# A fused attention and feed-forward block: the split of the row maxima moved to VectorE, operand rows laid 8 partitions apart, entry 0 laid out by transfers

**Profiler page.** The page is one execution under the profiler, slowest core; times in us unless marked ns, Lnnn a source line. Parts: engine busy times, 40 slices in busy tenths (PEclk is TensorE's granted clock), DMA queues, the critical chain, the costliest instruction groups (busy, mean ns, idle before and its releaser), DMA issues.

```text
span 313.3 us, 4297 instructions
## 1 busy us (share of the span) xinstructions
PE 194.4 (62%) x1469; PEld 85.7 (27%) x1469; DVE 138.0 (44%) x272; ACT 125.1 (40%) x175; POOL 118.2 (38%) x265
## 2 busy tenths in 40 slices
PE   1069968456378767674866576466855763977143
PEld 0033323112154242132322322123323221425022
DVE  5042554445147624743457156334681571243330
ACT  0032262855156753432357236123552462563021
POOL 4425383853004761134417711062133116052721
PEclk9995555779589975756599659695895597595775
DMA  4972012534200425500005055200000000000000
GB/s 121 329 271 34 2 47 52 72 75 97 35 4 0 59 38 76 95 10 2 0 5 67 12 94 80 39 19 2 2 8 12 2 2 17 5 4 15 17 17 17
DMA packets 15640, 14.50 MB, mean 46 GB/s; under 512 B 1890, under 2 KB 15092, under 8 KB 15604
## 3 DMA queue, kind: packets, MB, share of 16 engines
q1 hardware_dynamic: 12096, 10.70, 18.1%
q10 hardware_dynamic: 3524, 3.54, 3.5%
HBM read 5.65 MB, written 1.05 MB: 21 GB/s over the span
## 4 chain that ended last, share of the span: by engine, by line
PE 31%; POOL 18%; DVE 16%; issue 12%; ACTq 6%; DMA 5%; ACT 5%; SPq 4%; POOLq 1%; DVEq 0%
DVE nmx L757 9%; PE ps_exp L972 5%; DMA rows<-negm 5%; PE ps_max L964 4%; SPq L261 4%; PE ps_max L1002 4%; PE ps_max L1034 4%; PE ps_pv L991 3%; PE ps_exp L877 3%; POOL hq L448 2%; DVE hb L799 2%; DVE hs L804 2%; ACTq L626 2%; POOL ys L426 1%; POOL hs L444 1%
## 5 line engine op out<-in xcount | busy, mean ns | idle before, releaser
L757 DVE TENSOR_REDUCE nmx<-ps_max 128x2 f32<-128x512 f32 x128 | 82.4, 686 | 113.7 <-PE ps_max L964 113.7
L593 ACT ACTIVATE probs<-ps_exp 128x1024 f32<-128x1024 f32 x64 | 64.2, 1021 | 54.9 <-PE ps_exp L972 42.0
L991 PE MATMUL ps_pv<-probs,v_aug 128*32 128x256 f32 x512 | 52.4, 490 | 1.8 <-ACT probs L593 1.4
L964 PE MATMUL ps_max<-rows 64*128 64x256 bf16 x256 | 32.9, 345 | 16.4 <-issue 6.7
L972 PE MATMUL ps_exp<-rows 64*128 64x256 bf16 x256 | 31.0, 329 | 17.0 <-DMA rows<-negm 12.5
L306 POOL TENSOR_SCALAR rstd<-mv 128x1 f32<-128x1 f32 (+1 forms) x13 | 3.2, 247 | 69.7 <-DVE mv L790 56.9
L1017 PE MATMUL ps_exp<-identb,nm 128*24 128x128 bf16 x32 | 5.1, 252 | 28.7 <-POOL nm L416 28.7
L1034 PE MATMUL ps_max<-w1T,yT 128*128 128x512 bf16 x32 | 14.4, 548 | 12.4 <-DVE attT L777 6.6
L964 PEld LDWEIGHTS ps_max<-rows 64*128 64x128 bf16 x256 | 13.5, 115 | 28.0 <-issue 13.5
L640 ACT ACTIVATE hb<-ps_max,ys 128x512 f32<-128x512 f32 x16 | 11.0, 688 | 24.5 <-PE ps_max L1034 24.5
L972 PEld LDWEIGHTS ps_exp<-rows 64*128 64x128 bf16 x256 | 8.0, 100 | 41.0 <-DMA rows<-negm 15.5
(11 more groups left out here) (133 smaller groups left out, 281.8 us busy)
## 6 DMA issues: line engine op xcount, KB each, us to landing
rows<-parts SPq DMA_DIRECT2D x72, 64.0 KB
w_nat<-in_L_ffn_W ACTq DMA_DIRECT2D x2, 1024.0 KB, 14.0
rows<-aug SPq DMA_DIRECT2D x12, 128.0 KB, 4.5
c_sb<-in_ctx ACTq DMA_DIRECT2D x8, 128.0 KB, 9.3
out<-x_sb SPq DMA_DIRECT2D x8, 128.0 KB, 1.7
mask_b<-in_mask_Bx1x_fk SPq DMA_DIRECT2D x1, 768.0 KB, 11.3
rows<-parts SPq DMA_DIRECT2D x24, 32.0 KB
x_sb<-in_x SPq DMA_DIRECT2D x1, 512.0 KB, 13.9
```

The costliest lines, as they stand in the source:

```text
L593: nc.scalar.activation(probs[:, s % PROBS, :], ps_exp[:, exp_at[("exp", s)] % 2, :], ACT.Exp).then_inc(S["exp_done"], 1)
L757: nc.vector.tensor_reduce(nmx[:, b % 2, :, u // UQ * U + hh * UQ + u % UQ], ps_max[:, at % VEC, :].rearrange("t (c s) -> t c s", c=DC), AX ...
L964: ins = nc.tensor.matmul(bank[:, c * T:(c + 1) * T], at_rows(0, b, h)[:, c * 128:(c + 1) * 128], at_rows(1, b, h), start=True, stop=True)
L991: ins = nc.tensor.matmul(ps_pv[32 * j:32 * j + 32, 0:T], v_aug[:, b // 2 % 2, v0:v0 + 32], probs[:, g % PROBS, o:o + T], start=(half == 0 ...
```

**Starting point.**

| | before |
|---|---|
| median of 3 runs | 315.39 us (314.1 to 315.66) |
| profiled execution | 315.26 us, span 313.3 us |
| TensorE busy, share of span | 194.4 us, 62% |
| VectorE busy | 138.0 us, 44% |
| ScalarE busy | 125.1 us, 40% |
| GpSimd busy | 118.2 us, 38% |
| granted TensorE clock, mean | 0.735 |
| largest group: row maxima on VectorE, 128 of them | 82.4 us, 686 ns each |
| copying matmuls for entry 0, 48 of them | 12.1 us, 384 ns each |

**Computes.**

```python
# x, ctx: (8, 128, 256); mask: (8, 1, 256); 16 heads of 8 channels; T = S = 256
t = layernorm(x)
q, k, v = Wq @ t + bq, Wk @ ctx + bk, Wv @ ctx + bv          # per entry b, 128 x 256
dot  = q_h^T k_h / sqrt(8)                                   # per head: 256 x 256
m    = mask_t * mask_s
amap = softmax(m * dot - (1 - m) * 1e6) * m
x    = x + tanh(g_xattn) * (amap @ v)
y    = layernorm(x)
h    = silu(bitlinear(y, W1))      # 8-bit rows of y, ternary W1 (1024 x 256)
out  = x + tanh(g_ffn) * bitlinear(h, W2)
```

**Change tried.** The split of the maxima moves from GpSimd to VectorE. The turned shifts and the turned `y` go to free columns of the sums' bank `ps_pv` instead of the exponentials' banks, and ScalarE's copy of the shifts is followed by one transfer on SyncE's queue instead of two on ScalarE's. In `rows`, part `g` of a head now lies 8 partitions apart, so that one transfer serves both heads: 12 transfers a pair instead of 24, each sent when its part is ready. `rows` has three places instead of two. Entry 0's rows come by transfers. The lead of the maxima is 7 slots. The biases' reordering goes to VectorE, the first projection stands ahead of the biases' turn, weight loads and the later loads of the context go to SyncE's queue in pieces, and the weights' sums, rounding, clipping and turns come later. `y` is turned one step earlier, `h` one, the last product two.

```diff
-MASK_ROW = HD * len(SEGMENTS)
-SHIFT_ROW = MASK_ROW + 2
-AUG = HALF - MASK_ROW
+STEP = 8
+MASK_ROW, SHIFT_ROW = 6, 7
+AUG = 128 // STEP
+SHIFTS = 4
-    AHEAD = 8
+    AHEAD = 7
-    NM = 2 * PARTS * UQ
+    NM = 2 * SHIFTS * UQ
+    PLACES = 3
+    PIECES = 4
-        PE_ENTRY = {"shift0": 5 - AHEAD, "shift1": 9 - AHEAD, "att": 10, "back": 12, "y_turn": 18, "up0": 19, "up1": 21,
-                    "h_turn": 28, "down": 32}
-        DVE_ENTRY = {"att": 11, "back": 13, "y_max": 16, "silu0": 20, "silu1": 22, "h_max0": 23, "h_max1": 24, "down": 33}
-        POOL_ENTRY = {"nm0": 4 - AHEAD, "nm1": 8 - AHEAD, "y": 13, "y_quant": 16, "h_quant": 24}
+        PE_ENTRY = {"shift0": -3, "shift1": 1, "att": 10, "back": 12, "y_turn": 17, "up0": 19, "up1": 21,
+                    "h_turn": 27, "down": 30}
+        DVE_ENTRY = {"nm0": 3 - AHEAD, "nm1": 7 - AHEAD, "att": 11, "back": 13, "y_max": 15, "silu0": 20, "silu1": 22,
+                     "h_max0": 23, "h_max1": 24, "down": 31}
+        POOL_ENTRY = {"y": 13, "y_quant": 15, "h_quant": 24}
-        W_AT = {"w_total": -3, "w_round1": 0, "w_round2": 1, "w_clip": 3, "w_turn1": 9, "w_turn2": 11}
+        W_AT = {"w_sum1": 1, "w_sum2": 3, "w_total": 5, "w_round1": 7, "w_round2": 8, "w_clip1": 8, "w_clip2": 9,
+                "w_turn1": 12, "w_turn2": 14}
...
-        MIX = ("shift0", "shift1", "y_turn", "h_turn")
+        MIX = ("h_turn",)
+        SHIFT_COL, Y_COL = T, T + T // 2
...
+            def part_to_rows(queue, o, p, k, cols, done):
+                for g, by in enumerate(SEGMENTS):
+                    if by[o] == k:
+                        queue.dma_start(rows[g::STEP, p % PLACES, :, o, cols], parts[:, o, k, cols]).then_inc(done, 16)
...
+            def send_shift(b, half):
+                sp.wait_ge(S["shift_out"], 2 * b + half + 1)
+                dst = rows[SHIFT_ROW::2 * STEP, b // 2 % PLACES, UQ * half:UQ * (half + 1), 0, (b % 2) * T:(b % 2 + 1) * T]
+                sp.dma_start(dst, negm[:, half, :]).then_inc(S["shift_in"], 16)
...
-            act.wait_ge(S["ld_bias"], 32)
-            nc.scalar.activation(bias_p[:].rearrange("r (i d u) -> r i d u", i=2, u=U),
-                                 bias_r[:].rearrange("r (u i d) -> r i d u", u=U, i=2), ACT.Copy).then_inc(S["bias_row"], 1)
...
+            def split_shift(b, half):
+
+                dve.wait_ge(S["vec_out"], vec_end[("max", 2 * (U * b + UQ * (half + 1)) - 1)] + 1)
...
+                link(nc.vector.tensor_copy(to[0], src))
+                link(nc.vector.tensor_tensor(rest, src, to[0], ALU.subtract))
+                link(nc.vector.tensor_copy(to[1], rest))
+                nc.vector.tensor_tensor(to[2], rest, to[1], ALU.subtract).then_inc(S["nm_ready"], 1)
...
             def turn_shift(b, half):
-                bank = take_exp((f"shift{half}", b))
+                if b == 0 and half == 0:
+                    pe.wait_ge(S["qk_evac"], 2)
+                    pe.wait_ge(S["eye"], 2)
+                else:
+                    pe.wait_ge(S["shift_out"], 2 * b + half)
                 pe.wait_ge(S["nm_ready"], 2 * b + half + 1)
                 for c in range(DC):
-                    ins = nc.tensor.transpose(bank[0:NM, 64 * c:64 * (c + 1)].bitcast(BF16), nm3[:, half, c, :], identb[:])
-                ins.then_inc(S["exp_full"], 1)
+                    to = ps_pv[0:NM, SHIFT_COL + 64 * c:SHIFT_COL + 64 * (c + 1)].bitcast(BF16)
+                    ins = nc.tensor.transpose(to, nm3[:, half, c, :], identb[:])
+                ins.then_inc(S["shift_turned"], 1)
```

More of the change, by code:

```diff
@@ L165, in of_pair, with of_weights @@
             return [(w, p) for p in range(1, PAIRS) for w, at in table.items() if s == max(2 * U * p - AHEAD + at, 1 - AHEAD)]
-        def of_weights(s):
-            return [(w, 0) for w, at in W_AT.items() if s == at]
+        def of_weights(s, table=W_AT):
+            return [(w, 0) for w, at in table.items() if s == at]
         def of_v(at, first, s):
@@ L206, in gated_block, with shifts_before, ys_before @@
         turn_bank = {"k": exp_bank[0], "q": exp_bank[1], "bias": exp_bank[2], "v": exp_bank[3], "mask": ps_pv[:]}
+        SHIFT_COL, Y_COL = T, T + T // 2
         first_bank = {"k": ps_max[:, 0, 0:T], "q": ps_max[:, 1, 0:T]}
         second_bank = {"k": ps_max[:, 2, 0:T], "q": ps_pv[:, 0:T]}
[L209 to L214, removed]
         def at_rows(o, b, h):
             i = h % 2
-            return rows[HALF * i:HALF * (i + 1), b // 2 % 2, h // 2, o, (b % 2) * T:(b % 2 + 1) * T]
+            return rows[HALF * i:HALF * (i + 1), b // 2 % PLACES, h // 2, o, (b % 2) * T:(b % 2 + 1) * T]
+        def shifts_before(s):
+            return sum(1 for b in range(B) for h in range(2) if U * b + PE_ENTRY[f"shift{h}"] <= s)
+        def ys_before(s):
+            return sum(1 for b in range(B) if U * b + PE_ENTRY["y_turn"] <= s)
         def pair_cols(p):
@@ L255, in qk_to_rows @@
[L255 to L264, removed]
@@ L265, in _, with aug_to_rows @@
-            for n in range(2 * len(SEGMENTS)):
-                qk_to_rows(0, n)
+            def aug_to_rows(p, cols, done):
+                n = cols.stop - cols.start
+                for o in (1, 0):
+                    m = aug_m[:, o, p * 2 * T + cols.start:p * 2 * T + cols.stop].unsqueeze(1).to_broadcast([AUG, U, n])
+                    sp.dma_start(rows[MASK_ROW::STEP, p % PLACES, :, o, cols], m).then_inc(done, 16)
+                    c = aug_s[:, o, cols].unsqueeze(1).to_broadcast([AUG, U, n])
+                    sp.dma_start(rows[SHIFT_ROW::STEP, p % PLACES, :, o, cols], c).then_inc(done, 16)
@@ new lines, in part_to_rows @@
+            def part_to_rows(queue, o, p, k, cols, done):
+                for g, by in enumerate(SEGMENTS):
+                    if by[o] == k:
+                        queue.dma_start(rows[g::STEP, p % PLACES, :, o, cols], parts[:, o, k, cols]).then_inc(done, 16)
+            first = slice(0, T)
+            sp.wait_ge(S["aug_set0"], 2)
+            sp.wait_ge(S["dve_consts"], 2)
+            aug_to_rows(0, first, S["entry0_rows"])
+            for o in (1, 0):
+                sp.wait_ge(S["first_hi"], 2 - o)
+                part_to_rows(sp, o, 0, 0, first, S["entry0_rows"])
@@ new lines, in _ @@
+            sp.wait_ge(S["first_mid"], 1)
+            part_to_rows(sp, 1, 0, 1, first, S["entry0_rows"])
+            sp.wait_ge(S["first_low"], 1)
+            part_to_rows(sp, 1, 0, 2, first, S["entry0_rows"])
+            sp.dma_start(mrow[:, 2 * T:B * T], flat[:, 2 * T:B * T].to_broadcast([AUG, (B - 2) * T])).then_inc(S["ld_mrow"], 16)
+            sp.dma_start(x_sb[:, 2:4, :], x[2:4].rearrange("b c t -> c b t")).then_inc(S["ld_x2"], 16)
+            sp.dma_start(c_sb[:, 2:4, :], ctx_in[2:4].rearrange("b c t -> c b t")).then_inc(ld_c[2], 16)
@@ new lines, in _, with pair_part, load_weights @@
+            sp.wait_ge(S["aug_set0"], 4)
+            aug_to_rows(0, slice(T, 2 * T), aug_rows[0])
+            def pair_part(p, n):
+                k, o = n // 2, 1 - n % 2
+                sp.wait_ge(S[("qk_hi", "qk_mid", "qk_low")[k]], 2 * p + 2 - o)
+                part_to_rows(sp, o, p, k, pair_cols(p), qk_rows[p])
+            for n in range(2 * PARTS):
+                pair_part(0, n)
+            load_mask(2, B, S["ld_mask_rest"])
+            def load_weights(n):
+                w, i = n // PIECES, n % PIECES
+                c0, c1 = FC // PIECES * i, FC // PIECES * (i + 1)
+                if w == 0:
+                    sp.dma_start(w_nat[0].rearrange("p (c d) -> p c d", c=FC)[:, c0:c1],
+                                 W1.rearrange("(c p) d -> p c d", p=128)[:, c0:c1]).then_inc(S["ld_w1"], 16)
+                else:
+                    f0, f1 = FF // PIECES * i, FF // PIECES * (i + 1)
+                    sp.dma_start(w_nat[1].rearrange("p (a f) -> p a f", a=DC)[:, :, f0:f1],
+                                 W2.rearrange("(a p) f -> p a f", p=128)[:, :, f0:f1]).then_inc(S["ld_w2"], 16)
@@ L311, in _, with mask_rows @@
             inverse_std(mv[:, 0:1, 1], rstd[:, 0:1], minus_half[:, 0:1]).then_inc(S["rstd_ready"], 1)
[L313 to L321, removed]
+            pool.wait_ge(S["ld_mrow0"], 16)
             pool.wait_ge(S["dve_consts"], 1)
             first = slice(0, T)
-            rest = slice(T, B * T)
-            nc.gpsimd.tensor_scalar(aug[:, 1, first], mrow[:, first], aug_by[:, 0:1], aug_by[:, 1:2], ALU.mult, ALU.add)
-            nc.gpsimd.tensor_scalar(aug[:, 0, first], mrow[:, first], aug_by[:, 2:3], 0.0, ALU.mult, ALU.add).then_inc(S["aug_set0"], 1)
+            second = slice(T, 2 * T)
+            rest = slice(2 * T, B * T)
+            def mask_rows(cols, done):
+                nc.gpsimd.tensor_scalar(aug_m[:, 1, cols], mrow[:, cols], aug_by[:, 0:1], aug_by[:, 1:2],
+                                        ALU.mult, ALU.add).then_inc(done, 1)
+                nc.gpsimd.tensor_scalar(aug_m[:, 0, cols], mrow[:, cols], aug_by[:, 2:3], 0.0, ALU.mult, ALU.add).then_inc(done, 1)
```

(99 more changed lines are left out.)

219 lines of the change are left out of this document (89 added, 130 removed).

**Effect.** Change in run time: -19.9%.

| | before | after |
|---|---|---|
| median | 315.22 us | 252.69 us |
| ratio after/before, 95% interval | | 0.8011 (0.7965 to 0.8057) |
| profiled execution, span | 313.3 us | 250.9 us |
| first exponential starts | 56.8 us | 36.7 us |
| first to last exponential | 220.9 us | 180.2 us |

Medians here are of all executions of a kernel in one series; ratios leave out those over 1.5% slower than its fastest, which the record calls slow (one of the four after, 256.5 us).

The account below looks back on a forecast made before the run. The prediction took waits in the in-order programs, not a full engine, to set the time: 315.4 less 10.7 (bias wait), 11 (stretch to the first exponential) and 22 (loop waits) gives about 272 us, range 255 to 292.

Parts of the forecast that it names:

- Direction: Whole kernel: faster by over 0.5%, chance 0.92; waits in the in-order programs set the time, TensorE busy 62%, VectorE 44%.
- The loop: First to last exponential: about half of TensorE's 28.7 us and 12.5 us waits for split and shift rows goes, 22 us.
- The tail: After the last exponential, some 36 us: gains little, with no term of its own in the sum.
- the sum: Whole kernel: 315.4 - 10.7 - 11 - 22 = about 272 us.
- The start: Before the first exponential: most of TensorE's 10.7 us bias wait goes, and 11 us more from first maxima to first exponential.
- The stretch from there to the first exponential: First maxima to first exponential: from 26 us to some 15 us with maxima, split, turn and one landing, saving 11 us.
- That what is saved at the start is saved at the end: Start to end of kernel: the start's 10.7 us and 11 us are taken whole off the total time.
- The way to the other side: Loop: sixteen shift-row transfers on SyncE each stall 6.13 us, 98 us instead of 12.5 us, about 345 us; slower 0.06.
- That the turns leave the exponentials' banks: Loop: the shifts' turn leaves the exponentials' banks, one of the edits behind the 22 us, with no size of its own.

**Why the prediction was right in its direction and wrong in its size.**

The main cause of the measured outcome is the order of GpSimd's program. In the kernel before, the split of the maxima and the quantisation of `y` stood behind the quantisation of `h` of another entry in the same step, and TensorE stood before the turns that need them. With only that order changed in the kernel before (split first, `h` last) it took 284.2 us against 315.28 us: 31.1 of the 62.5 us by the medians (24 us against the fastest execution of the kernel before in that series, 308.18 us). Undone one at a time in the changed kernel, the split back on GpSimd gave 270.46 us and the quantisation of `y` one step later, behind `h`, gave 277.52 us, against 252.69 us. These sums overlap and are not to be added.

- **Direction, and that waits set the time and not a full engine: right.** The loop's gain is 31.1 us less idle time of TensorE and 9.6 us less busy time. The tail gained little, as forecast: 1.6 us.
- **The loop (the 64 slots, first exponential to last), forecast as 22 us, half of the 41 us of waits for split and shift rows: mis-sized.** It measured 40.7 us. Two things were missed. First, the wait for the split was read as the price of the split, most of which would stay on the path; it was a queue. Of the longest wait, 6.36 us, the split took 1.05 us; the maxima it needs were done before the wait began, and the rest was the quantisation of `h` and `y` ahead of it. Second, the quantisation and the turn of `y` one step earlier counted for nothing in the sum, although TensorE's wait for `yq`, the quantised `y`, was in the same list of waits (9.0 us). With the split alone moved to VectorE the kernel took 299.73 us, with the split put first on GpSimd 294.98 us, and in both the wait for `yq` had grown to some 17 us: both have to come out from behind `h`.
- **The clock left out of the sum: missed.** With fewer and shorter waits the granted clock in the loop was 0.84 instead of 0.75, the same score matmul took 320 ns on average instead of 345 ns, and TensorE was busy 9.6 us less. How it depends on the waits stays open: with only GpSimd's order changed in the kernel before (split first, `h` last) TensorE was idle 13.2 us less in the loop and busy 9.9 us less, with the split alone put first idle 15.2 us less and busy only 0.9 us less. Around one wait of 6.36 us in the kernel before the granted clock went from 1.00 to 0.50. The Trainium skill ("TensorE: Matmul & The Clock Gate", section "What's actually happening") describes the same two levels, 1.2 and 2.4 GHz, with the lower one after idling; the trace agrees, with 0.50 behind that wait.
- **The start, forecast as 10.7 us of waiting for the biases and 11 us behind it: 20.1 us, the total right by luck, since its two parts were off in opposite directions.** The first maxima came 13.6 us earlier (30.4 to 16.8 us); biases and loads moved alone in the kernel before gave 8.0 us of that (22.4 us). The stretch from there to the first exponential lost 6.5 us, not 11 us: it took 19.9 us, not the forecast 15 us. In it the first shift rows were sent 2.6 us after they were ready, behind weight loads on SyncE, and two casts of the first split were held 2.1 us beside GpSimd's memsets, neither of which was in the sum.
- **That what is saved at the start is saved at the end: not borne out where it was tried.** With the biases and the loads moved in the kernel before, entry 0 still laid out by matmuls, the first exponential came 8 us earlier. Alone it gave 2.7 us by the medians (4.9 us by the ratio), with a loop that was 7.2 us longer, and on top of the reordered GpSimd program 0.5 us (283.69 against 284.2 us, inside the scatter): the loop behind was held by its own waits.
- **The way to the other side, each of the sixteen shift transfers a stall of 6.13 us behind bulk transfers on SyncE, priced at 345 us: it happened twice and small.** TensorE waited 5.7 us in all for shift rows, less than the 12.5 us before, but both waits stood behind transfers that SyncE issued late, 2.6 and 1.2 us after the shifts were ready. (By the prediction's own terms the price should have been at least 315.4 - 10.7 - 11 - 28.7 + 98 - 12.5 = 350.5 us.) With the shifts sent by two transfers from ScalarE instead, the first exponential came 2.7 us earlier, but the changed kernel took 270.56 us, 17.9 us more, because issuing them (1.13 us a pair) stood in ScalarE's program ahead of the copies out of the sums' bank. How much of this held the kernel before, where the copy out of the sums' bank stood ahead of the issuing, no run shows.
- **That the turns leave the exponentials' banks, counted into the loop's gain: no part of it in the changed kernel.** With the turns put back there the changed kernel took 250.38 us.

Open: with GpSimd's order and the front of the start put into the kernel before, 283.69 us remain against 252.69 us. By the two traces 12.2 us of the difference lie ahead of the first exponential and 20.9 us in the loop, while the tail is 3.0 us longer after the change. These last 31 us belong to what was changed together and not wholly taken apart: entry 0 by transfers (first exponential at 36.7 instead of 48.9 us), the single transfer of shifts, the three places with parts sent early, the weights' later work, the lead of 7. The trace of that run shows TensorE waiting 18.2 us for shift rows and 11.6 us for exponentials, where the changed kernel has 5.7 and 0.5 us. Two transfers of shifts put back on ScalarE in the changed kernel do not bring these waits back (3.6 us for shift rows, and none of the exponent scores for exponentials), so it is not that edit alone that removes them; which one does was not tried.

**What to carry to other kernels.**

When a wait names a cheap instruction as its releaser, look at what stood ahead of that instruction on its own engine before costing its move: the length of the wait can be that queue, and reordering within the engine may give what moving the work gives (here 294.98 us with the split put first on GpSimd, 299.73 us with it on VectorE). Once one chain is taken out of such a queue, look for the next one in it, since the wait moves there. A gain at the start is worth its size only if the loop behind it has no wait of its own that takes it up.

**What the runs showed of the hardware that was not expected.**

Small VectorE instructions can be held by one on GpSimd. The split of the maxima is two casts and two subtractions on a tile of 128x16. Its second cast takes 183 ns at the median, but 1.75 us and 1.12 us in two places of the kernel after, ending with the GpSimd instruction that runs beside it:

```profile
24.76 1.85 POOL L423 MEMSET v_aug<- 128x2080 f32 x1
24.89 1.75 DVE L784 CAST nm<-nm_rest 128x16 bf16<-128x16 f32 x1
...
127.68 1.28 POOL L385 TENSOR_TENSOR qk<-qk,mask_b 128x512 f32<-128x512 f32 x1
127.87 1.12 DVE L784 CAST nm<-nm_rest 128x16 bf16<-128x16 f32 x1
```

The Trainium skill ("SBUF — State Buffer", section "SBUF: two separate sides") says that GpSimd and those VectorE instructions that run in a two-port mode (or have two inputs in SBUF, against a GpSimd instruction that reads it) share a pair of ports as an exclusive lock: whichever starts first has it for its whole instruction. The trace agrees: GpSimd's started first, and the ends are 26.61 and 26.64 us, 128.96 and 128.99 us; in which mode the casts ran no run shows. The first cast of the earlier split was held too (0.68 us). These three casts, in two of the sixteen splits, cost some 3.0 us of VectorE's time, so a move of small work from GpSimd to VectorE does not always leave GpSimd behind.
